# The first image's last eight groups scale the turned u instead of the unit matrix

## The edit

`unit_scaled` says which groups scale the unit matrix. It held for groups 0 to 15 (the first image), and holds now for groups 0 to 7. `scaled`, the two `scale_u` and `spread` ask it.

```diff
 def unit_scaled(G):
 
-    return G < GROUPS
+    return G < GROUPS // 2
```

## The program it belongs to

```python
def step(h, inp):
    dt_t, B_t, C_t, x_t = inp
    dA = jnp.exp(dt_t[:, :, None] * A)
    h = dA * h + dt_t[:, :, None] * B_t[:, None, :] * x_t[:, :, None]
    y_t = jnp.einsum('bdn,bn->bd', h, C_t)
    return (h, y_t)
...
h = _layernorm(h + mamba(h)); h = _layernorm(h + experts(h))
```

## Where the time went without the edit

| | |
|---|---|
| median of 3 runs | 684.38 us (684.06 to 686.53) |
| profiled execution, its own time | 685.04 us |
| its span in the profile | 683.2 us |
| TensorE products busy | 634.6 us, 93% |
| TensorE weight loads busy | 575.6 us, 84% |
| VectorE busy | 511.5 us, 75% |
| GpSimd busy | 492.0 us, 72% |
| ScalarE busy | 484.3 us, 71% |
| chain that ended last | PE 61%, ACT 18%, DVE 12% |

### One profiled run, no edit

The page is one execution under the profiler, slowest core; times in us unless marked ns, Lnnn a source line. Parts: engine busy times, 40 slices in busy tenths (PEclk is TensorE's granted clock), DMA queues, the critical chain, the costliest instruction groups (busy, mean ns, idle before and its releaser), DMA issues.

```text
span 683.2 us, 13868 instructions
## 1 busy us (share of the span) xinstructions
PE 634.6 (93%) x4726; PEld 575.6 (84%) x4726; DVE 511.5 (75%) x834; ACT 484.3 (71%) x1270; POOL 492.0 (72%) x364
## 2 busy tenths in 40 slices
PE   8779998989799998899989998999989999999996
PEld 8669898878678997799978987899878888988885
DVE  2789887988788979877888979778976776734323
ACT  1479968689999798778889788679878777412110
POOL 0058785879979887688889886788898888723222
PEclk9999999999989999999999999999999999999999
DMA  7401102112124333463244443462254553425761
GB/s 237 154 24 47 50 26 92 48 46 71 47 82 137 117 107 123 128 190 98 97 142 148 140 125 99 144 193 94 87 160 133 179 174 108 126 71 160 228 203 43
DMA packets 36655, 79.83 MB, mean 117 GB/s; under 512 B 5149, under 2 KB 15882, under 8 KB 36586
## 3 DMA queue, kind: packets, MB, share of 16 engines
q1 hardware_dynamic: 35360, 78.58, 37.1%
q10 hardware_dynamic: 1226, 0.37, 0.2%
HBM read 77.95 MB, written 0.98 MB: 116 GB/s over the span
## 4 chain that ended last, share of the span: by engine, by line
PE 61%; ACT 18%; DVE 12%; issue 6%; POOL 2%; DVEq 0%; POOLq 0%; ACTq 0%
ACT da L932 11%; PE pM L702 10%; PE pGG L677 8%; PE pXX L619 8%; PE pYY L635 8%; PE pGG L685 5%; DVE hs L1235 5%; ACT dT L945 4%; PE pYY L637 3%; PE pXX L621 3%; PE pF L545 2%; PE pXX L436 2%; DVE pF L1161 2%; POOL hc L1386 2%; PE pXX L677 1%
## 5 line engine op out<-in xcount | busy, mean ns | idle before, releaser
L1386 POOL TENSOR_TENSOR hc<-hs,cb 128x768 f32<-128x768 f32 x192 | 349.2, 1832 | 55.2 <-DVE hs L1235 33.2
L1235 DVE TENSOR_TENSOR_SCAN hs<-da,pXX 128x384 f32<-128x384 f32 x342 | 315.5, 945 | 80.1 <-PE pXX L621 68.0
L932 ACT ACTIVATE da<-dt,aneg 128x191 f32<-128x191 f32 x768 | 279.1, 444 | 0.0
L635 PE MATMUL pYY<-idn,hc 128*128 128x128 f32 x768 | 155.2, 284 | 0.9 <-POOL hc L1386 0.8
L1398 POOL TENSOR_TENSOR hm<-hm,rwb 128x384 f32<-128x384 f32 x64 | 64.0, 1000 | 93.3 <-DVE hm L1247 88.7
L619 PE MATMUL pXX<-idn,dT 128*128 128x128 f32 x576 | 115.7, 283 | 11.6 <-DVE hs L1235 10.8
L635 PEld LDWEIGHTS pYY<-idn,hc 128*128 128x128 f32 x768 | 121.7, 201 | 2.7 <-POOL hc L1386 2.0
L945 ACT ACTIVATE dT<-uT,bt 128x384 f32<-128x384 f32 x192 | 106.7, 606 | 0.0
L637 PE MATMUL pYY<-idn,hc 128*128 128x128 f32 x384 | 105.5, 275 | 0.0
L619 PEld LDWEIGHTS pXX<-idn,dT 128*128 128x128 f32 x576 | 70.6, 142 | 37.3 <-issue 23.1
L702 PE MATMUL pM<-dn_w,hm 128*96 128x192 f32 x512 | 94.7, 329 | 1.6 <-POOL hm L1398 1.6
(11 more groups left out here) (195 smaller groups left out, 728.2 us busy)
## 6 DMA issues: line engine op xcount, KB each, us to landing
gu_w<-wgu SPq DMA_DIRECT2D x64, 384.0 KB, 3.3
cb<-c_dram SPq DMA_DIRECT2D x64, 384.0 KB, 3.7
dn_w<-wd SPq DMA_DIRECT2D x64, 192.0 KB, 2.4
rwb<-rw_dram SPq DMA_DIRECT2D x64, 192.0 KB, 3.7
xb<-x SPq DMA_DIRECT2D x4, 192.0 KB, 4.6
inw<-in_w SPq DMA_DIRECT2D x1, 576.0 KB, 6.0
out<-outb SPq DMA_DIRECT2D x4, 144.0 KB, 2.0
outw<-out_w SPq DMA_DIRECT2D x1, 288.0 KB, 8.8
```

The costliest lines, as they stand in the source:

```text
L635: pe.matmul(y_sum[c][:, 0:128], hc[:, v % HC, e, 0:TA, a], idn[:, 0:128], start=(first and a == 0), stop=(last and a == 1), is_transpose=T ...
L932: act.activation(da[:, v % DA, a * T + 1:(a + 1) * T], dt[:, b % 2, c, 1:T], ACT.Exp, scale=aneg[:, c, n:n + 1]).then_inc(s["da_ready"], 1)
L1235: dve.tensor_tensor_scan(hs[:, v % HS, at], da[:, v % DA, at], (pG + pX)[x_bank(2 * v + e)][:, 0:2 * T], 0.0, ALU.mult, ALU.add).then_inc( ...
L1386: pool.tensor_tensor(hc[:, v % HC].rearrange("p e t a -> p e a t"), hs[:, v % HS].rearrange("p (e a t) -> p e a t", e=2, a=2), cb[:, G % C ...
```

## Measured

New time over old: 1.0056, so slower.

The kernel after takes 687.98 us (median of 7 runs, 687.04 to 691.11) where the kernel before takes 684.37 us (7 runs). The ratio is 1.0056, 95% interval 1.004 to 1.0072, which makes it about 3.8 us slower. The profiled execution took 689.38 us, 1.4 us above the median, so its rows may hold more loss than a usual run has.

The account below looks back on a forecast made before the run. The chain was put on TensorE to about 109 us, then mostly ScalarE: 6.5 us added less 2 us saved, 4.5 us slower, 684.4 to 688.9 us, a little caught in the pause: 688.5 us, 8 in 10 between 684.0 and 692.5 us.

Parts of the forecast that it names:

- the price of one group: On ScalarE, five copies for each group, 0.505 us each with 384 columns against 0.29 us with 128: 1.08 us more.
- 0.33 us less for a half step on TensorE: Three transposes of about 0.34 us replace products of 0.67 us in each half step; 2 us for each group.
- 2.8 us of room at 100 to 109 us: ScalarE was taken to have this room there, so TensorE's saving of about 2 us could come off the path.
- the six groups 10 to 15 all count, 6.5 us: Groups scaled while ScalarE is the chain, four before its pause and two after, were to add 6.5 us.
- VectorE enter ScalarE's pause later by all that ScalarE lost: The pause between ScalarE's busy stretches (115 to 129, 140 to 157 us) was to give little back, VectorE entering it later.
- TensorE's relief: Only group 8's half steps lie on TensorE's part of the chain, so about 2 of eight groups' 16 us come off.
- the delay of the first image: The later images were to work as before and start later by the first image's difference.

## Afterwards

### Why the prediction was right in its sum and wrong in four of its steps

Forecast was 688.5 us, from 2 us less on TensorE's part of the path and 6.5 us more on ScalarE's; measured were 687.98 us, a ratio of 1.0056 (1.004 to 1.0072). Direction and time were right. They came out of terms that were off and partly made up for each other, so it is in good part luck that the sum came within about 0.5 us.

**The main cause.** The wide copies of ScalarE make the loss. With these copies alone, TensorE's products and GpSimd's narrow copy kept, the kernel takes 690.31 us (ratio 1.0083); with the transposes alone, all copies kept narrow, it takes 680.34 us (0.9945). So with the transposes in place the wide copies cost 7.6 us, from 680.34 to 687.98 us. About 2.9 us of that is a wait, as a move of one instruction shows. The copies of groups 8 and 9 stand in ScalarE's queue ahead of the tanh of z for the second image, and hold it back by 2.13 us. TensorE, now lighter, comes early to the x projection and waits 2.50 us for the gate that is made from this tanh, and ScalarE's next decays stand behind the x projection's result. With the tanh moved ahead of the copies of group 9 and four decays, and all else as after the change, the kernel takes 685.05 us, level with the kernel before (1.0004, 0.9993 to 1.0014). The same move on the kernel before gives nothing (0.9994). Another 3.2 us are the copies of groups 10, 14 and 15, told below. The rest, about 1.5 us, is not found; GpSimd's wide sixth copy, which no run has alone, may have a part in it.

**Right: the price of one group.** Five copies were put at 1.08 us more for each group; the tanh, with two groups ahead of it, is late by 2.13 us, 1.07 us for each. The Trainium skill (ScalarE: Activation LUTs, What ACT_TABLE_LOAD costs) puts ScalarE at 0.833 ns for each column, which for 256 more columns is an estimate of 0.21 us for a copy; the trace agrees, with 0.505 us where 0.29 us were. Right too: 0.33 us less for a half step on TensorE.

**Wrong: that ScalarE had 2.8 us of room at 100 to 109 us.** The sum had no term for the copies of groups 8 and 9, and took ScalarE's idle time at 100 to 109 us for room. It was none. It was the wait for the x projection (3.92 us before the copy of its result, in the kernel before), and the x projection waits for a tanh that ScalarE itself makes at 96 us. Copies ahead of the tanh lengthen that loop of ScalarE, VectorE, TensorE and ScalarE, and the copy of the result came 3.34 us later, not earlier: 1.37 us by the loop, as in the two kernels where the clock stayed full there (the wide copies alone, and the change with filler products for TensorE), and the other 2 us by the half clock.

**Wrong: that the six groups 10 to 15 all count, 6.5 us.** With the change in these six groups alone, wide copies and transposes, the kernel is 2.7 us slower (ratio 1.004, 1.0027 to 1.0052). The prediction had VectorE enter ScalarE's pause later by all that ScalarE lost. VectorE's polynomial starts from an exponential that has only group 10's copies ahead of it, and 26.20 us later its result is copied, with and without the wide copies between; VectorE is busy for 10.90 of 11.00 us at 129 to 140 us before the change and after it. The copies of three groups went into the pause, whose idle time fell from 8.67 to 5.46 us. Only group 10 ahead of it and 14 and 15 behind it are left, 3 x 1.07 = 3.2 us in the trace.

**Mis-sized: TensorE's relief.** It was put at 2 us, the half steps of group 8 alone. But in the kernel before, the chain of waits runs through the half steps of group 9 too, twelve in all. The first of group 8 and the last of group 9 there are:

```profile
94.34 0.45 PE pGG L613 x4
...
108.60 0.45 PE pXX L613 x4
```

Twelve times 0.33 us make 4.0 us, and the transposes alone are worth 3.8 us (ratio 0.9945, 0.9932 to 0.9957). In the change most of it was lost again to the wait for the gate, 2.9 us.

**Not carried whole: the delay of the first image.** The later images were taken to start later by the full difference. In the profiled execution ScalarE's first copies for the second image start 6.25 us later (159.25 us, before 153.00 us), but the span is only 4.3 us longer. No run shows what gives the other 2 us back.

**Not in the prediction: the clock.** From that wait for the gate on TensorE ran at the half clock, 1.2 of 2.4 GHz, from 100.0 to 106.8 us of the profiled execution (0.62 in the mean of 100 to 109 us), and from the start of the x projection to the copy of its result it took 4.43 us where it took 2.40 us. The Trainium skill (TensorE: Matmul & The Clock Gate, What's actually happening) says that activity releases the throttle. The trace agrees: the clock fell after 92 to 100 us, where TensorE was busy for 5.84 of 8.00 us; before the change it was busy there for all 8.00 us. But it is not the main cause. With the wide copies alone the clock stayed full there, the mean granted clock of each of the four runs was 0.983 of full, within the 0.977 to 0.989 of the kernel before, and the kernel was 5.7 us slower. With one more product of zeros in each half step the clock stayed full there too, and the kernel took 689.98 us; with the transposes alone the half clock came at 114 us and the kernel was faster. With the tanh moved ahead, ten of twelve runs had a mean clock of 0.971 to 0.976, as after the change (0.967 to 0.977), and took at most 685.82 us. How much of the change's loss in a usual run the half clock makes stays open, since only one execution of each kernel has a trace.

### What to carry to other kernels

Idle time of an engine is room only if what ends it does not hang on that engine's own earlier work: follow the wait back, and if it comes round to the same engine, work put ahead of that point lengthens the loop (2.13 us of copies made its result 1.37 us late at the full clock here). The opposite holds in a pause whose start and end are both set by another engine's chain: work put inside is free up to the idle time, and only what stands ahead of the chain's start or behind its end counts. When a change shifts load between engines, look in the slower one's queue for a small operation that another engine waits for, and move it ahead of the new work; here that gave 2.9 us back.

### What had not been expected of the hardware

TensorE's granted clock fell to half in the middle of a busy kernel, at 100 us, after 8.00 us of which it was busy for 5.84, and the first three products of the x projection then took 2.20 us where they took 1.14 us. It also fell, to 0.74 in the mean of 109 to 120 us, in the kernel with the transposes alone, which is 3.8 us faster: a lower clock in the profile is not by itself a loss.
